# Attention on one Trainium2 core: the DMA queue's order within a half step, and who splits the turned row maxima

## The edit

In a half step, SyncE's queue now issues the maxima ahead of the gathering of the batch before's sums and ahead of the load of a group's operands; the load comes last in the first half step of each group. The spreading of the second half's inverses, and the reciprocal on VectorE that feeds it, move from half step 0 to half step 1 of the next batch. ScalarE copies the transposed maxima from PSUM once, to a float32 tile, instead of twice; GpSimd makes the float16 high part from that tile and then, as before, the low part. The wait for the maxima sent two half steps earlier moves from ScalarE to GpSimd, and ScalarE waits for GpSimd's split of the half step before.

```diff
@@ -780,6 +780,7 @@
         s_filled = sem("s_filled")
         s_read = sem("s_read")
         max_split = sem("max_split")
+        high_split = sem("high_split")
         gated = sem("gated")
         av_done = sem("av_done")
         o_copied = sem("o_copied")
@@ -847,17 +848,14 @@
             sp.dma_start(wo[:], w_o.rearrange("(k p) n -> p k n", p=P)).then_inc(wo_in, 16)
             for b in range(batches):
                 for g in range(GROUPS):
-                    if not (b == batches - 1 and g > 0):
-
-                        sp.wait_ge(av_done, SLOTS * b + HALVES * KT * g + av0)
-                        maxima.load_step(sp, b + (g > 0), (g + GROUPS - 1) % GROUPS)
                     for half in range(HALVES):
                         hs = HALVES * g + half
                         if hs:
                             send_outputs(b, hs - 1)
                         elif b:
                             send_outputs(b - 1, HALF_STEPS - 1)
-                            gather_outputs(b - 1, 1)
+                        if hs == 1 and b:
+                            spread_inverses(b - 1, 1)
                         if hs == HALF_STEPS - 1:
                             gather_outputs(b, 0)
                         if turns_maxima(b, KT * hs + TURN_KT):
@@ -865,7 +863,11 @@
                         if hs == HALF_STEPS - 1:
                             spread_inverses(b, 0)
                         if hs == 0 and b:
-                            spread_inverses(b - 1, 1)
+                            gather_outputs(b - 1, 1)
+                        if half == 0 and not (b == batches - 1 and g > 0):
+
+                            sp.wait_ge(av_done, SLOTS * b + HALVES * KT * g + av0)
+                            maxima.load_step(sp, b + (g > 0), (g + GROUPS - 1) % GROUPS)
                         if hs == HALF_STEPS // 2:
 
                             if b:
@@ -977,10 +979,9 @@
                 step, use = HALF_STEPS * b + s // KT + 1, S_USE[b, s, "turn"]
                 half, turned = step % HALVES, psum[0:UNITS, use % S_BANKS, 0:P]
                 act.wait_ge(s_filled, use + 1)
-                act.wait_ge(maxima.max_in[half], 2 * MAX_ROWS * 16 * (step // HALVES) + maxima.MAX_IN0)
-                nc.scalar.activation(max_turned[:, half], turned, ACT.Copy, scale=1.0 / maxima.MAX_UNIT)
-                nc.scalar.activation(maxima.max_parts[:, half, 0], turned, ACT.Copy,
-                                     scale=1.0 / maxima.MAX_UNIT).then_inc(s_read, 1)
+                if HALF_STEPS * b + s // KT:
+                    act.wait_ge(max_split, HALF_STEPS * b + s // KT)
+                nc.scalar.activation(max_turned[:, half], turned, ACT.Copy, scale=1.0 / maxima.MAX_UNIT).then_inc(s_read, 1)
 
             def read_projection(b, tile, use):
 
@@ -1031,7 +1032,7 @@
                             maxima.reduce_max(dve, hs % HALVES, unit, UNITS * (n_half + HALVES) + unit, max_use(b, s, j))
                     if kt == 6 and hs == HALF_STEPS - 1:
                         invert_sums(b, 0)
-                    if kt == 6 and hs == 0 and b:
+                    if kt == 0 and hs == 1 and b:
                         invert_sums(b - 1, 1)
             invert_sums(batches - 1, 1)
 
@@ -1044,6 +1045,9 @@
                 step, use = HALF_STEPS * b + s // KT + 1, S_USE[b, s, "turn"]
                 half = step % HALVES
                 pool.wait_ge(s_read, use + 1 + read0)
+                pool.wait_ge(maxima.max_in[half], 2 * MAX_ROWS * 16 * (step // HALVES) + maxima.MAX_IN0)
+                nc.gpsimd.tensor_copy(maxima.max_parts[:, half, 0], max_turned[:, half]).then_inc(high_split, 1)
+                pool.wait_ge(high_split, HALF_STEPS * b + s // KT + 1)
                 nc.gpsimd.tensor_tensor(maxima.max_parts[:, half, 1], max_turned[:, half], maxima.max_parts[:, half, 0],
                                         ALU.subtract).then_inc(max_split, 1)
```

## The program it belongs to

```python
xn = layernorm(x)                                   # x: (16, 1024, 256)
q = (xn @ Wq).reshape(B, T, 16, 16)
k = jnp.repeat((xn @ Wk).reshape(B, T, 4, 16), 4, axis=2)
v = jnp.repeat((xn @ Wv).reshape(B, T, 4, 16), 4, axis=2)
weights = softmax(einsum('bqhd,bkhd->bhqk', q, k) * 16 ** -0.5)
s = einsum('bhqk,bkhd->bqhd', weights, v).reshape(B, T, 256) @ Wo
g = silu(ffn(xn))                                   # silu(xn @ wg.T) * (xn @ wu.T), then @ wd.T; 768 hidden
out = x + s * g
```

## Where the time went without the edit

| what | value |
| --- | --- |
| median of 3 executions | 3513.22 us |
| profiled execution, its own time | 3503.45 us |
| its span in the profile | 3501.6 us |
| mean granted TensorE clock | 0.984 |
| PE (matmul) busy | 3313.1 us, 95% |
| DVE busy | 2846.7 us, 81% |
| ACT busy | 2558.3 us, 73% |
| POOL busy | 662.2 us, 19% |
| chain that ended last | PE 62%, SyncE's queue 6%, ACT 4%, DMA 3% |

### One profiled run, no edit

The page is one execution under the profiler, slowest core; times in us unless marked ns, Lnnn a source line. Parts: engine busy times, 40 slices in busy tenths (PEclk is TensorE's granted clock), DMA queues, the critical chain, the costliest instruction groups (busy, mean ns, idle before and its releaser), DMA issues.

```text
span 3501.6 us, 58340 instructions
## 1 busy us (share of the span) xinstructions
PE 3313.1 (95%) x21187; PEld 1067.9 (30%) x21187; DVE 2846.7 (81%) x2999; ACT 2558.3 (73%) x5152; POOL 662.2 (19%) x776
## 2 busy tenths in 40 slices
PE   7999999979999999999999999999999999999996
PEld 3555555532222222222222222222222222222222
DVE  5555555569999989898989898989898989898982
ACT  2444444328888888888888888888888888888886
POOL 3444444410010111111010101010202020101011
PEclk9999999979999999999999999999999999999998
DMA  3222222231222222222222222222222213131311
GB/s 101 84 82 80 82 80 83 84 79 37 82 66 78 73 63 74 63 73 63 77 65 79 64 77 63 75 61 81 58 80 56 87 49 96 48 94 50 93 55 50
DMA packets 323428, 252.58 MB, mean 72 GB/s; under 512 B 126848, under 2 KB 283776, under 8 KB 323200
## 3 DMA queue, kind: packets, MB, share of 16 engines
q1 hardware_dynamic: 323200, 249.56, 24.6%
HBM read 155.06 MB, written 93.32 MB: 71 GB/s over the span
## 4 chain that ended last, share of the span: by engine, by line
PE 62%; SPq 6%; ACT 4%; DMA 3%; issue 2%; DVE 1%; POOL 0%; ACTq 0%; POOLq 0%
PE psum L907 26%; PE psum L896 22%; PE psum L123 10%; PE psum L925 4%; SPq L101 2%; ACT probs L999 2%; ACT o_sum L973 2%; DMA q_stack<-max_parts 1%; SPq L103 1%; DMA outputs<-o_sum 1%; DVE minus_max L152 1%; SPq L843 1%; SPq L822 0%; SPq L818 0%; SPq L104 0%
## 5 line engine op out<-in xcount | busy, mean ns | idle before, releaser
L152 DVE TENSOR_REDUCE minus_max<-psum 128x1 f32<-128x1024 f32 x2048 | 2421.9, 1219 | 263.7 <-PE psum L123 206.1
L999 ACT ACTIVATE probs<-psum 128x512 f32<-128x512 f32 x4096 | 2153.5, 602 | 427.4 <-PE psum L896 417.0
L896 PE MATMUL psum<-q_stack,k_stack 50*128 50x512 f16 x4096 | 1265.8, 385 | 99.1 <-DMA q_stack<-max_parts 40.4
L907 PE MATMUL psum<-probs,v_ones 128*32 128x512 f32 x8192 | 1099.4, 608 | 20.3 <-ACT o_sum L973 20.1
L123 PE MATMUL psum<-k_stack,q_stack 48*128 48x512 f16 x4096 | 1085.2, 388 | 19.3 <-DVE minus_max L152 18.2
L896 PEld LDWEIGHTS psum<-q_stack,k_stack 50*128 50x128 f16 x4096 | 300.5, 94 | 1438.9 <-ACT probs L999 1263.6
L1047 POOL TENSOR_TENSOR max_parts<-max_turned,max_parts 16x128 f16<-16x128 f32 x127 | 53.1, 418 | 1788.5 <-ACT max_parts L982 1788.5
L442 DVE SCALAR_TENSOR_TENSOR h_t<-psum,silu_gate 128x512 f32<-128x512 f32 x192 | 132.8, 692 | 223.6 <-ACT silu_gate L673 223.6
L564 PE MATMUL psum<-xn_high,w_half 128*128 128x512 f16 x768 | 292.2, 380 | 9.0 <-issue 9.0
L123 PEld LDWEIGHTS psum<-k_stack,q_stack 48*128 48x128 f16 x4096 | 225.6, 94 | 243.8 <-DVE minus_max L152 222.2
L564 PE MATMUL psum<-xn_low,w_half 128*128 128x512 f16 x768 | 291.9, 380 | 0.0
(11 more groups left out here) (76 smaller groups left out, 1406.5 us busy)
## 6 DMA issues: line engine op xcount, KB each, us to landing
q_stack<-q_parts SPq DMA_DIRECT2D x768, 64.0 KB, 2.5
outputs<-o_sum SPq DMA_DIRECT2D x128, 256.0 KB, 2.4
x_t<-x SPq DMA_DIRECT2D x32, 512.0 KB, 4.5
q_parts<-parts SPq DMA_DIRECT2D x64, 256.0 KB, 2.1
gate_rows<-gate_t SPq DMA_DIRECT2D x32, 512.0 KB, 3.2
x_b<-x SPq DMA_DIRECT2D x16, 1024.0 KB, 7.6
gate_b<-gate_rows SPq DMA_DIRECT2D x16, 1024.0 KB, 9.9
o_b<-outputs SPq DMA_DIRECT2D x64, 256.0 KB
```

The costliest lines, as they stand in the source:

```text
L152: self.nc.vector.tensor_reduce(self.minus_max[:, half, unit:unit + 1], self.psum[:, bank:bank + 2].rearrange("p a n -> p (a n)"), AX.X, AL ...
L896: pe.matmul(psum[:, use % S_BANKS], maxima.k_stack[rows, g, kt * P:(kt + 1) * P], maxima.q_stack[rows, g, half, HEAD_AT[j]], start=True, s ...
L907: ins = pe.matmul(psum[32 * j:32 * j + 32, O_BANK], maxima.v_ones[:, g, kt], probs[:, kt % NR, HEAD_AT[j]], start=(kt == 0), stop=(kt == K ...
L999: nc.scalar.activation(probs[:, kt % NR, j], psum[:, use % S_BANKS], ACT.Exp, scale=SCORE_SCALE).then_inc(s_read, 1)
```

## Measured

New time over old: 0.9838, so faster.

| | before | after |
| --- | --- | --- |
| median | 3506.59 us (4 runs, 3496.36 to 3514.96) | 3449.71 us (4 runs, 3447.32 to 3449.93) |
| ratio after to before, 95% interval | | 0.9838 (0.9805 to 0.9870) |
| profiled execution, its span | 3503.45 us, 3501.6 us | 3449.93 us, 3448.1 us |
| PE busy | 3313.1 us | 3297.4 us |
| mean granted clock | 0.984 | 0.990 |

The kernel became 56.9 us faster, 1.6%.

The account below looks back on a forecast made before the run. The prediction took TensorE to set the attention stage's pace, with VectorE close behind. From 3513 us it took 62 us for the maxima waits with their clock loss and 4 us for ScalarE, giving 3447 us, range 3425 to 3476.

Parts of the forecast that it names:

- The main cause: First score matmul of a half step, 15 times: idle for the maxima's DMA, 40.4 us in total, 2.7 us each.
- some 6 us earlier: SyncE's queue at the batch's start: maxima put in front leave some 6 us earlier and land before they are needed.
- The clock: TensorE around the maxima wait: granted clock falls from 1.00 to 0.94, so the wait costs more than its idle time.
- The size: Groups with projections, 47.2 against 42.7 us: 4.5 us times fifteen is 67, taken as 62; with ScalarE's 4 us added.
- ScalarE's copy: Copy taken from ScalarE: worth little, as PE's ACT waits are short and spread over 126 places; 4 us of gain.
- The longer way of the maxima: GpSimd's added copy: lengthens the maxima's way by perhaps half a microsecond, against several microseconds of room.
- The end figure: Whole kernel: likeliest time 3447 us, range 3425 to 3476; faster by over 0.5% has chance 0.88.
- What made the maxima late: SyncE's queue at the batch's start: 19 loads, store and gathering ahead; maxima go out 13.1 us after the loads begin.
- The other side: Odd half steps' maxima late, 3 us in two half steps per batch, about 3550 us; slower by over 0.5%: 0.04.

## Looking back

### Why the prediction was right, and where it was right by luck

**The main cause.** Once in each of 15 batches the first score matmul of a half step waited for the row maxima's DMA, because SyncE's queue had 19 load issues, a store and the gathering of the batch before's sums ahead of it. The change sends the maxima first, and that wait of 40.4 us in total is gone. With the new queue order alone (and the reciprocal that moves with it) the kernel took 3448.46 us, with the full change 3449.71 us, against 3502 to 3507 us before. The prediction named this wait, its place and the queue as its reason; that step is shown. It let the maxima leave some 6 us earlier, without a working; measured from the matmul that transposes them they leave 8.1 us earlier, 2.0 us behind it and not 10.1 us.

**The clock.** The prediction said that the wait costs more than its idle time because TensorE's granted clock falls behind it. That is shown: PE's busy time, for the same 21187 matmuls, fell by 15.7 us from 3313.1 us to 3297.4 us and the mean granted clock rose from 0.984 to 0.990. In the changed kernel the maxima were then held back in one half step of each of 15 batches. Held until the fifth slot's weighted values of the half step were summed, they gave 17 waits, mostly of 1.0 us and 16.8 us in all, left the clock at 1.00 behind them and cost 11.8 us. Held one slot longer, they gave 15 waits of 3.36 us, 50.5 us idle and 34.6 us more of busy time. The clock's two levels are 1.2 and 2.4 GHz; 0.73 over 10 us is a mixture of both. The Trainium skill, "TensorE: Matmul & The Clock Gate", section "HAM oscillation — how this bites in real kernels", describes a like pattern, a wait for a DMA that throttles TensorE anew each time, and takes the loss as half of the throttled time. By that page's rule an estimate from a mean of 0.73 over 10 us is 5.4 us throttled and 2.7 us lost; the run with the 3.36 us waits lost 34.6 / 15 = 2.3 us per wait, near it.

**The size.** The gain was forecast at 66 us and measured at 56.9 us; the step that failed is the scaling of one batch to fifteen. Sixty-two microseconds were forecast from one batch, whose first group took 47.2 us against 42.7 us for the next: 4.5 us times 15, and 5 us off because the mean wait is shorter. Measured, 40.4 us of idle time and 15.7 us of PE's busy time went, 56.1 us, and 2.1 us came back as a longer wait at the kernel's end; the traces differ by 53.5 us, 3.6 us per batch. The batch read was worse than the mean in both terms: its wait was 3.17 us and the mean 2.7 us, and the clock fell in it, which it did behind only 11 of the 15 waits. These are the ten microseconds behind four waits of the kernel before (length, busy by engine, granted clock, DMA share, GB/s; the clock is the third number from the end):

```profile
1128.30:1138.30 10.00, 9.50 (x65) 2.54 (x65) 8.05 (x7) 8.42 (x18) 1.88 (x3) 1.00 0.24 80
1296.30:1306.30 10.00, 9.50 (x53) 2.70 (x53) 6.45 (x6) 6.82 (x14) 1.45 (x2) 0.83 0.21 79
1465.70:1475.70 10.00, 9.79 (x50) 2.58 (x52) 5.75 (x5) 5.92 (x12) 1.46 (x2) 0.72 0.18 67
2650.60:2660.60 10.00, 9.51 (x65) 2.54 (x65) 8.06 (x7) 8.44 (x18) 1.87 (x3) 1.00 0.22 79
```

The second of them is the batch that the sum was built on; the first and the last, with waits of 2.67 and 2.71 us, kept their clock. Windows behind all fifteen waits would have shown this spread where one batch could not.

**ScalarE's copy.** Four microseconds were added for the copy taken from ScalarE; no gain is seen. With ScalarE's single copy and GpSimd's two parts alone the kernel took 3502.13 us, ratio 1.0000 (0.9984 to 1.0015), an interval of some 5 us either way. Sharper is the other pair: the full change, which has the single copy, took 3449.71 us (3447.32 to 3449.93), and the new order without it 3448.46 us (3447.05 to 3450.57). PE waited 35.7 us for ScalarE's exponentials in either, as in the kernel before; no matmul waited for the 249 ns copy that went away. The longer way of the maxima, with a GpSimd copy of 280 ns, shows no cost either: alone it left the waits for their DMA at 38.5 us, against 40.4 us before.

**The end figure.** The forecast was 3447 us and the kernel took 3449.71 us, but two errors met in it. The gain was put at 66 us and was 56.9 us, and the base was the median of three runs, 3513.22 us, where more runs gave 3503 to 3507 us. A gain of 56.9 us from 3506.6 us and one of 66 us from 3513.2 us end 2.5 us apart, so that the forecast came this close is luck.

**What made the maxima late.** The prediction put the delay on the loads, the store and the gathering together. All of them stand ahead in the queue, but moving either the loads or the gathering is enough: with only the loads moved behind the maxima the kernel took 3452.83 us, with only the gathering moved (and the reciprocal with it) 3450.78 us, and in both PE waits for the maxima nowhere. The waits were 1.7 to 3.5 us long; the loads moved alone let the maxima leave 7.9 us earlier, the gathering moved alone 3.7 us. The moved reciprocal probably has a small worth of its own, which the forecast left out: in the run with only the loads moved, where it stayed, PE waited 15 times more for VectorE, 0.25 us each and 3.9 us in total, each time behind the reciprocal. It was not moved by itself.

**The other side.** Late maxima in odd half steps, the way in which the change was to end slower, did not appear: PE's list after the change has no wait for that DMA at all. Even with the maxima of the even half step held until the fifth slot, only two of 15 odd half steps waited for theirs, 1.6 and 0.2 us.

### What to carry to other kernels

Where one queue issues everything in program order, put the small transfer that a waiting engine needs next in front of the bulk that is needed a stage later, and count the issue time of what stands ahead (here 8.8 us for 19 loads), not its bytes: a load of 64 KB took the queue 0.43 us in the median, a maxima transfer of 2 KB 0.64 us. A short wait of TensorE should be priced in two terms, idle time and the change of PE's busy time at the same number of matmuls, and over all its occurrences rather than from one. Before pricing a shorter instruction of an engine that is not the limit, look whether PE's waits end on that instruction: here ScalarE was busy 73% of the time, no matmul waited for its copy, and taking the copy away showed no gain.

### What the runs showed of the hardware that was not expected

Whether a wait costs the clock does not follow from its length alone in the middle range: in the kernel before, waits of 2.67, 2.61, 2.71 and 1.74 us left it at 1.00, while waits of 2.03, 2.05 and 2.23 us were followed by 0.83 over 10 us. The kernel with the split alone, in which the same 15 waits stand, shows it too: 1.82, 2.08 and 2.64 us were followed by 1.00, 1.78, 1.81 and 1.96 us by 0.83 to 0.84. All 17 waits of 0.2 to 1.6 us in the kernel with the maxima held until the fifth slot kept the clock, and all 15 of 3.35 to 3.40 us in the one held a slot longer lost it. The two kernels at those ends scattered by 3.5 and 4.9 us between runs, the kernel before by 21 us in 13 runs. In those 13 runs the mean granted clock goes down as the time goes up, from 0.986 in the fastest (3493.22 us) to 0.980 in the slowest (3514.19 us); an estimate from these two shares, 0.006 of 3503 us, is 21 us, as much as the scatter.

The four maxima transfers land at different speeds for the same bytes. In the kernel before, PE went on 6.4 us after their issue began (1289.97 to 1296.34), right behind the gathering's transfers; in the held kernels, with nothing issued just ahead, 4.2 us (1289.09 to 1293.33) and 3.8 us (1300.52 to 1304.36). The difference, 2.1 and 2.5 us, is enough to account for held waits that were 1 to 2 us shorter than expected. Whether the gathering's traffic or its place in the queue makes the difference was not tried.
